# Sharing out the attention's PSUM banks anew: two for the maxima's scores, three for the logits

**Profiler page.** How to read it: one execution, slowest core, us unless ns; L and a number is a source line. 1 busy time by engine, 2 the same in 40 slices (tenths; PEclk the granted TensorE clock), 3 DMA queues, 4 the chain that set the end, 5 groups by cost and what they waited for, 6 DMA issues and landing times. The chain is left out here.

```text
span 1530.0 us, 30402 instructions
## 1 busy us (share of the span) xinstructions
PE 1339.4 (88%) x9298; PEld 902.8 (59%) x9298; DVE 995.6 (65%) x2781; ACT 755.4 (49%) x1577; POOL 612.5 (40%) x758
## 2 busy tenths in 40 slices
PE   3689999999999999999999679997729999999997
PEld 3345556655555556556554354554418887877875
DVE  6797887778777877787778467676634443443432
ACT  2356665665556555666566352121105555555543
POOL 1123322333233323332232221677754555555555
PEclk9799999999999999999999899999869999999999
DMA  9211221122112111221111021465434666665655
GB/s 276 66 59 57 69 66 63 64 67 67 64 60 69 63 62 65 67 67 63 62 65 44 31 74 37 159 221 179 155 132 75 104 96 96 101 99 93 98 87 74
DMA packets 134866, 134.60 MB, mean 88 GB/s; under 512 B 24128, under 2 KB 128320, under 8 KB 134720
## 3 DMA queue, kind: packets, MB, share of 16 engines
q1 hardware_dynamic: 108608, 96.96, 20.3%
q0 software_dynamic: 26112, 35.81, 13.9%
HBM read 34.49 MB, written 47.33 MB: 53 GB/s over the span
## 5 line engine op out<-in xcount | busy, mean ns | idle before, releaser
L418 ACT ACTIVATE PR<-logit 128x512 f32<-128x512 f32 x640 | 368.0, 607 | 321.7 <-PE logit L566 321.2
L671 DVE CUSTOM_DVE_ANT_0 score<-score,causal 128x384 f32<-128x384 f32 (+1 forms) x512 | 314.0, 638 | 127.9 <-PE score L542 125.9
L351 POOL TENSOR_SCALAR_AFFINE_SELECT PR<-PR 128x640 f32<-128x640 f32 (+2 forms) x384 | 173.0, 482 | 440.5 <-ACT PR L418 440.5
L542 PE MATMUL score<-KS,QS 96*128 96x128 bf16 (+3 forms) x1024 | 273.8, 307 | 12.9 <-DMA KS<-part 7.4
L566 PE MATMUL logit<-QS,KS 98*128 98x256 bf16 (+3 forms) x1024 | 241.8, 302 | 48.8 <-DMA QS<-nm 20.4
L1588 POOL DMA_INDIRECT out<-e_y,e_rows x136 | 211.7, 1557 | 177.0 <-issue 93.6
L1488 PE MATMUL e_pu<-ew_hi,e_xT 128*128 x544 | 194.5, 398 | 0.0
L1573 DVE TENSOR_TENSOR e_h<-e_gate,e_pu 128x256 f32<-128x256 f32 x136 | 57.3, 421 | 204.6 <-ACT e_gate L1558 197.2
L566 PEld LDWEIGHTS logit<-QS,KS 98*128 98x128 bf16 x1024 | 86.5, 98 | 142.4 <-ACT PR L418 81.6
L579 PE MATMUL opsum<-PR,V_sb 128*17 128x512 f32 (+3 forms) x2048 | 154.0, 442 | 2.0 <-issue 2.0
L542 PEld LDWEIGHTS score<-KS,QS 96*128 96x128 bf16 x1024 | 100.4, 98 | 84.5 <-issue 37.2
(11 more groups left out here) (161 smaller groups left out, 2313.7 us busy)
## 6 DMA issues: line engine op xcount, KB each, us to landing
QS<-part SPq DMA_DIRECT2D x384, 64.0 KB, 2.6
KS<-part SPq DMA_DIRECT2D x384, 64.0 KB, 2.6
e_rows<-sorted_rows SPq DMA_DIRECT2D x136, 129.0 KB, 2.5
out<-sums SPq DMA_DIRECT2D x16, 512.0 KB, 3.2
x_sb<-x SPq DMA_DIRECT2D x3, 2048.0 KB, 18.6
x_sb<-ew SPq DMA_DIRECT2D x12, 512.0 KB, 5.2
out<-e_y,e_rows POOLq DMA_INDIRECT x136, 3.9
x_sb<-x SPq DMA_DIRECT2D x4, 512.0 KB, 5.4
```

The costliest lines, as they stand in the source:

```text
L351: pool.affine_select(out=v, in_=v, compare_op=ALU.is_ge, fill=0.0, base=0, pattern=([[0, v.shape[1]]] if k < 2 else []) + [[1, P]], channe ...
L418: act.activation(PR[:, g % 2, k // 5, k % 5, :], logit[:, n % 2, :], ACT.Exp).then_inc(logit_free, 1)
L542: mm = pe.matmul(out, QS[0:ROWS1, h, qt * P:(qt + 1) * P], KS[0:ROWS1, h, 0:cols], start=True, stop=by_add)
L671: dve.tensor_tensor_reduce(out=score[:, n % 3, 0:cols], in0=score[:, n % 3, 0:cols], in1=causal[:, S - cols:S], scale=1.0, scalar=2 * MASK ...
```

**Starting point.**

- median of three runs: 1535.38 us
- the profiled execution: 1531.74 us, its span 1530.0 us
- busy over the span: TensorE, its weight loads: 1339.4 us (88%), 902.8 us (59%)
- busy over the span: VectorE, ScalarE, GpSimd: 995.6 us, 755.4 us, 612.5 us
- busy from 300 to 500 us (attention): TensorE, VectorE, ScalarE, GpSimd: 186.99, 157.20, 120.24, 60.73 us
- granted TensorE clock from 300 to 500 us: 1.00
- scores' matmuls (L542), 1024: 273.8 us busy, 12.9 us idle before
- logits' matmuls (L566), 1024: 241.8 us busy, 48.8 us idle before
- weight loads of the logits (L566): 86.5 us busy, 142.4 us idle before, 81.6 of it until ScalarE
- exponentials (L418), 640: 368.0 us busy, 607 ns each, 321.7 us idle before, until TensorE
- maxima with the mask (L671), 512: 314.0 us busy, 638 ns each, 127.9 us idle before, until TensorE

**Computes.**

```python
def attn(x, WQ, WK, WV, WO):
    Q = jnp.einsum('bsd,hkd->bhsk', x, WQ)
    K = jnp.einsum('bsd,hkd->bhsk', x, WK)
    V = jnp.einsum('bsd,hkd->bhsk', x, WV)
    scores = jnp.einsum('bhqd,bhkd->bhqk', Q, K) / math.sqrt(16)
    scores = jnp.where(causal, scores, -jnp.inf)
    probs = jax.nn.softmax(scores, axis=-1)
    attn = jnp.einsum('bhqk,bhkv->bhqv', probs, V)
    return jnp.einsum('bhsv,hdv->bsd', attn, WO)
x = x + attn(layernorm(x), WQ, WK, WV, WO)
x = x + experts(layernorm(x), ...)     # 8 experts, two for each token, and a shared one
```

**Change tried.** The score units get two banks and the logit units three. Unit n of the scores now uses bank n mod 2 and waits for the reader of unit n - 2, not n - 3; the turn is such a unit. Unit n of the logits uses bank n mod 3, counted through all batches (a batch has 40 units, which 3 does not divide), and waits for the reader of unit n - 3, not n - 2. Instructions and their order stay as they are.

```diff
-    score = ctx.enter_context(nc.psum_tensor("score", [P, 3, S], F32))
-    logit = ctx.enter_context(nc.psum_tensor("logit", [P, 2, S], F32))
+    score = ctx.enter_context(nc.psum_tensor("score", [P, 2, S], F32))
+    logit = ctx.enter_context(nc.psum_tensor("logit", [P, 3, S], F32))
...
-            act.activation(PR[:, g % 2, k // 5, k % 5, :], logit[:, n % 2, :], ACT.Exp).then_inc(logit_free, 1)
+            act.activation(PR[:, g % 2, k // 5, k % 5, :], logit[:, (b.times(NG * U2) + n) % 3, :], ACT.Exp).then_inc(logit_free, 1)
...
             n = g * U1 + u
-            if not (b.first and n < 3):
-                pe.wait_ge(max_free, b.times(NG * U1, n - 2))
+            if not (b.first and n < 2):
+                pe.wait_ge(max_free, b.times(NG * U1, n - 1))
...
-            bank = score[:, n % 3, :]
+            bank = score[:, n % 2, :]
...
             n = g * U2 + u
-            if not (b.first and n < 2):
-                pe.wait_ge(logit_free, b.times(NG * U2, n - 1))
+            if not (b.first and n < 3):
+                pe.wait_ge(logit_free, b.times(NG * U2, n - 2))
```

More of the change, by code:

```diff
@@ L550, in max_turn @@
             pe.wait_ge(max_free, b.times(NG * U1, n))
-            pe.transpose(score[0:GH * TB, n % 3, 0:P], mx[:, g % 2].rearrange("p j t -> p (j t)"), ident[:]).then_inc(max_full, 1)
+            pe.transpose(score[0:GH * TB, n % 2, 0:P], mx[:, g % 2].rearrange("p j t -> p (j t)"), ident[:]).then_inc(max_full, 1)
         def logit_unit(b, g, u):
             n = g * U2 + u
-            if not (b.first and n < 2):
-                pe.wait_ge(logit_free, b.times(NG * U2, n - 1))
+            if not (b.first and n < 3):
+                pe.wait_ge(logit_free, b.times(NG * U2, n - 2))
             if u == 0:
@@ L565, in logit_unit @@
                 h = GH * g + j
-                mm = pe.matmul(logit[:, n % 2, off:off + cols], KS[0:ROWS2, h, kb * P:(kb + 1) * P],
+                mm = pe.matmul(logit[:, (b.times(NG * U2) + n) % 3, off:off + cols], KS[0:ROWS2, h, kb * P:(kb + 1) * P],
                                QS[0:ROWS2, h, kb * P:S], start=True, stop=True)
@@ L670, in reduce_max @@
             if qt >= 2:
-                dve.tensor_tensor_reduce(out=score[:, n % 3, 0:cols], in0=score[:, n % 3, 0:cols], in1=causal[:, S - cols:S],
+                dve.tensor_tensor_reduce(out=score[:, n % 2, 0:cols], in0=score[:, n % 2, 0:cols], in1=causal[:, S - cols:S],
                                          scale=1.0, scalar=2 * MASKED, op0=ALU.add, op1=ALU.max,
@@ L675, in reduce_max @@
             dve.tensor_reduce(mx[:, g % 2, heads[0]:heads[0] + len(heads), qt],
-                              score[:, n % 3, 0:cols * len(heads)].rearrange("p (j k) -> p j k", k=cols),
+                              score[:, n % 2, 0:cols * len(heads)].rearrange("p (j k) -> p j k", k=cols),
                               AX.X, ALU.max).then_inc(max_free, 1)
@@ L687, in max_parts @@
                 dve.wait_ge(nm_in[1], b.times(64))
-            src = score[0:GH * TB, n % 3, 0:P]
+            src = score[0:GH * TB, n % 2, 0:P]
             dve.tensor_scalar(nm[:, 0, :], src, -1.0, None, ALU.mult).then_inc(nm_high, 1)
```

**Forecast.** TensorE was taken to bound the attention, so the time moves by its own waits: 64 groups x (0.55 us stall - 0.2 us given back) = 22 us on 1535.4, so 1557 us, range 1539 to 1579.

**After the run.** Slower: a run takes 2.5% more time than it did.

The changed kernel took 1574.05 us (median of four runs, 1569.51 to 1577.07) against 1535.81 us of the kernel before beside it: a ratio of 1.0251, with a 95% interval of 1.023 to 1.0272. It is 38 us slower. The profiled execution took 1572.35 us, its span is 1570.6 us, against 1530.0 us.

A forecast was written before the change was run, and what follows sets the result against it.

The forecast's parts named there:

- The stall behind the turn: Between turn and product: the second score unit waits for VectorE's reads of the turn, costing 0.55 us a group on the mean.
- the wait for an exponential ahead of the product: Ahead of the probabilities' product: 0.24 us of the 0.52 us shown comes back, mostly replaced by a wait for VectorE's reductions.
- the turn's bank is the reason: Behind the turn: with two score banks the second unit takes the turn's own bank; logits 1.1 us later in one group.
- What the third logit bank gives back: Ahead of the product and at the group's end: removed waits for exponentials return 0.2 us a group.
- the turn waits for the last maximum anyway: At the group's end: waits up to 0.7 us give little back, as the next turn waits for VectorE's last maximum.
- The sum: Over the attention's 64 groups: 64 x (0.55 - 0.2) = 22 us added to the path, giving 1557 us.
- The other side, 1516 us: In the attention: exponentials' waits vanish in full, 0.8 us a group, against a 0.5 us stall; chance of faster 0.11.

**Why the prediction was right or wrong.**

The prediction was 1557 us, with a range of 1539 to 1579 us and a chance of 0.82 for slower. It came out at 1574 us: slower, inside the range, and 38 us where 22 us had been forecast.

**The cause.** With only the score bank taken away, and two logit banks as before (one bank idle), the kernel took 1571.35 us, 1.0249 times the kernel before, as against 1.0251 for the whole change. The missing third score bank is the whole loss. It acts in one stretch of each step, from the transpose of the maxima (the turn) to the product of the probabilities, which went from 22.32 to 25.12 us a batch of four steps; the rest of the steps went from 27.46 to 27.17 us. VectorE comes to the new group's maxima late, 1.05 to 1.88 us behind the turn by the kind of step (in the latest one behind a sum, statistics and the negative maxima). With three banks TensorE goes on two score units, and logits and transposes with them, before it needs a bank that VectorE has not emptied; with two banks it stops one unit sooner, once in each of the 49 steps looked at, for 0.77 us. The second score unit then starts 0.44 to 1.27 us later than before, the third 0.33 to 1.01 us, and the product still 0.31 to 0.97 us. Between the third unit and the product next to nothing is given back. That less work of VectorE ahead of the first maximum would give it back was not tried.

**The stall behind the turn, 0.55 us a group: too small.** The forecast said that the second score unit waits until VectorE has read the turn, with the logits behind it 1.1 us later in one sort of step and near 0.6 us later in another, and that later units take up a part of it. The wait appeared in all 49 groups; in a step of the first sort the logits moved by 1.27 us, in one of the second by 0.65 us (from 1.06 to 1.71 us behind the turn). Over the stretch from turn to product the loss is 0.65 us a group on the mean (5.727 to 6.377 us). The third unit takes up 0.2 us and the units behind it nothing; the forecast had expected more of them. That the wait for an exponential ahead of the product would mostly be replaced by one for VectorE's maxima had been forecast, and held: 0.48 us of a weight load's wait became 0.39 us in the step shown.

**That the turn's bank is the reason: wrong as the main cause.** The forecast hung on the turn using a score bank. With the turn moved to the product's bank the changed kernel came to 1555.70 us, 11.0 us less than the 1566.74 us that it took with only ScalarE's copy of the product at the earlier place which the move needs. The third score unit waited up to 0.9 us for VectorE's first maximum instead. The same move made the kernel before faster, to 0.9941 of its time, and the two sharings were still 30 us apart. The turn is merely the first of VectorE's late reads that TensorE meets. Nor is it mainly the ready work held up behind the stall: with logits and transposes put ahead of the second and the third score unit the wait fell from 37.6 to 5.4 us in 640 us and the kernel took 1578.72 us, since VectorE then waited for the third unit.

**What the third logit bank gives back, 0.2 us a group: too large.** The waits for exponentials did vanish (12.8 us of idle matmul pipe and 61.8 us ahead of weight loads in 640 us, down to none and 3.4 us). The second part of the step shrank by 0.086 us a group on the mean (6.823 to 6.737 us), nearly all of it in step 0; in the other three the next turn comes no sooner. In the step shown it waits 0.50 us for VectorE's last maximum. And what step 0 gains, step 1 loses behind the turn: with two score and two logit banks 6.25 us from turn to product, with two and three 6.51 us. The kernel with two and two took the same time within the intervals (1.0249 and 1.0251), so the net worth is at most a few microseconds. That the turn waits for the last maximum anyway had been forecast, and held; the sum still put 0.2 us there, where 0 would have been nearer.

**The sum.** 0.55 - 0.2 = 0.35 us a group was forecast; 0.650 - 0.086 = 0.56 us was measured (means over 62 steps), and 64 x 0.56 = 36 us. A few microseconds more lie outside these steps, 2.9 us of them in a stretch behind the attention that took 54.0 us before at a granted clock of 0.91 and 56.9 us after at 0.85. Both terms missed in the same direction, so the range held by its width; the mechanism behind the first term, the stop at the second score unit, was right.

**The other side, 1516 us**, needed 0.8 us a group from the logits. The 61.8 us of waits behind this figure (1.2 us a group rather than 1.1, as the steps are 12.4 us apart) are those of weight loads; the matmuls of the logits waited 12.8 us for exponentials in the 51 groups of 640 us, so 0.25 us a group was all that the matmul pipe could gain, and even that was worth next to nothing where another engine's work set the next mark.

The Trainium skill, "Perfetto Trace Analysis", section Matmul Optimizations, advises to see that all eight PSUM banks are used. Here the kernel with seven banks in use (two and two) took 1.0249 times the kernel before, and that with eight (two and three) 1.0251: the eighth bank was worth nothing to the logits, and 38 us to the scores. The Trainium skill, the same page, section Matmuls, says that matmul groups should rotate through banks so that their emptying overlaps the next group. The trace of the kernel before agrees: from 303.31 us TensorE writes the next score unit while VectorE, from 303.30 us, reads the one before. How many banks rotate matters too, as the third score bank is worth 38 us.

**What to carry to other kernels.**

Give a bank to the pair of engines that wait for each other on the path, not to the pair whose wait looks longest: take the wait as a gain only if the next mark (here the turn) does not hang on somebody else. Cut a step at two such marks and compare both parts; that showed at once where the loss was and that the third logit bank gave nothing. When a stall is charged to one semaphore, move that user away before blaming it: if the wait appears at the next unit, as here, the depth of the queue is at fault. Filling the stall with other work did not help here, as the engine at the other end ran dry. And follow a delay unit by unit behind its start: that shows where it is set, and whether anything behind it takes it up.

**What else the runs showed.**

The stretch between the last transposes of the attention's output and the first matmul of the shared expert has the same instructions in all eight kernels and lasts either 53.5 to 54.0 us or 56.8 to 56.9 us. The windows' row of that stretch, before and after (busy by engine, granted TensorE clock, DMA share, GB/s):

```profile
867.60:921.60 54.00, 34.50 (x420) 26.55 (x419) 34.39 (x112) 28.48 (x53) 13.24 (x27) 0.91 0.26 74
```

```profile
903.60:960.50 56.90, 37.91 (x420) 28.85 (x418) 34.32 (x112) 28.39 (x53) 13.27 (x27) 0.85 0.25 70
```

Five of the profiled executions had a mean granted clock of 0.90 to 0.94 there and the short time, three had 0.85 and the long one, and the three are of different kernels: the changed one, the kernel before with the turn moved, and the changed one with the altered order. The difference is nearly all in the last output products of the attention, 16 matmuls that took 3.69 us at a granted clock of 1.00 before and 6.45 us at 0.57 after:

```profile
868.84 3.69 PE L522 MATMUL misc<-wo_sb,attnT 128*128 128x256 f32 x16 [0.83 <-ACT attnT L403]
```

```profile
905.04 6.45 PE L522 MATMUL misc<-wo_sb,attnT 128*128 128x256 f32 x16 [0.78 <-ACT attnT L403]
```

It was the same in two of the others: 6.64 and 6.62 us at 0.55. In three that had the short time, before among them, these matmuls took 3.69 us. So it seems that 2.9 us of the 40.6 us between the two spans are not the banks'. TensorE is lightly loaded in the whole stretch, 34.5 us busy in 54 us. What decides between the two clocks was not tried.
